# Moving weight loads, low-part splits and value products in a two-phase attention and mixture kernel

## The chip, the cores and the metric

One Trainium2 chip, one core of it. The metric is device time in microseconds of one execution of the whole kernel. Engines are TensorE (PE; PEld is its weight load), VectorE (DVE), ScalarE (ACT), GpSimd (POOL) and SyncE (SP), which issues most transfers (DMAs).

## The reference

Eight batches of 256 tokens, width 1024. A gated cross-attention (32 query heads in 8 groups that share a key and value head of width 32) and then a gated feed-forward with a mixture of 8 low-rank experts, two of them chosen per token:

```python
x = x + tanh(g_xattn) * attention(layernorm(x), ctx, ctx, Wq, bq, Wk, bk, Wv, bv, Wo, bo)
h = layernorm(x)
top2, chosen = top_k(h @ gate_w.T, 2)
w_full = softmax(top2) spread to the 8 experts
lora = sum over e of w_full[e] * (h @ lora_A[e].T) @ lora_B[e].T
x = x + tanh(g_ffn) * (h @ base_w.T + base_b + 2 * lora)
```

## The kernel before

All products keep float32 accuracy by a split: a tensor is rounded to a short format (`HI`, written by ScalarE) and the rest is kept as `LO` (written by VectorE or GpSimd: raw less hi), and each product is the sum of three, hi with hi, hi with lo and lo with hi. So each weight that arrives by DMA has a landing place (`RAW`), is copied to its hi part and then split into its lo part, before TensorE can use it in full.

There are two phases. The attention phase runs over the 8 batches (`all_batches`: the first, a loop over six, the last), and in each over 8 steps `s`, one per key head. A unit is one (batch, step). In step `s` TensorE makes the scores of the next unit (`scores`, L728, twice two groups; VectorE's `score_max`, L1209, must have emptied the bank), a query projection half (`q_proj`, L661), the value products of the unit before (`pv`, L759 and L763), a transpose of the next unit's negated maxima (`maxima_t`, L736), and this unit's transposed scores (`scores_t`, L746), and pieces of the next batch's key and value projection (`kv_piece`, L627 and L631). Queries and keys go out to DRAM (`queries_out`, `keys_out`) and come back stacked, hi and lo parts above each other in 96 rows (`queries_in`, `keys_in`, three transfers of 128 KB each into `Qstack` and `Kstack`). Two more rows of `Qstack`, the hi and lo parts of the maxima, come from ScalarE: `maxima_out` (L999) copies the transposed maxima to `mT`, and `maxima_in` (L1006) sends them there; `scores_t` waits for them (`m_ld`), so that its exponentials need no subtraction. The maxima themselves are split on VectorE by a small CAST (`mx`, L1221) and a subtraction (L1223). GpSimd adds the chunks of the exponentials (`add_chunks`, L544, a 128x512 sum, twice a step) and in steps 0 and 1 splits the next batch's ctx halves (`ctx_lo`, L535), which ScalarE copies first (`ctx_hi`).

Each engine runs its own instruction list in order, and the lists meet at semaphores. What stands where in a list is written out by hand. At the start the list of SP is the one that begins with `queries_out(0, 0)` (L377 on); ScalarE's has `w1_hi` of Wq's piece 2, then `k_hi(0, 1)`, `w1_hi` of piece 3 and `maxima_out(0, 0)`; VectorE's has `w1_lo` of piece 2, `k_lo(0, 1)` and then the first `score_max`. Wq and Wo share the place `W1`, each in four pieces of 256 columns (1 MB). In TensorE's list the first scores stand behind the key pieces, and `kv_piece(0, 4)` between the first unit's score groups waits for `k_lo(0, 1)`; the next unit's first scores wait for the maxima_out of the first (`mt_ok`).

In the last batch there is no next batch to prepare. Steps 4 to 7 hold the first half of the output projection instead (`first_o`, L794, 6 products in each of 8 slots: hi parts of Wo first, lo parts where they are made), and around them Wo is loaded piece by piece (`load_wo`, SP), copied (`w1_hi`, ScalarE, steps 1, 2, 4, 5) and split in 8 row groups of 128x1024 (`wo_lo`, L1237, VectorE, steps by `WO_ROWS`); the attention result comes back from DRAM and is copied (`y_hi`) and split (`y_lo`). At the end SP loads the bias, the rows of x and the feed-forward weights (`first_loads`, `load_wb`). The feed-forward phase then runs over 16 row groups without much change of its rhythm.

Of the kernel before, what the change touches and what calls it, by code (L numbers as in the profile page):

```python
# [83 lines left out]
def build(nc, x, ctxT, wq, wkv, wo, fwT, lbT, bq, bk, bv, bo, bb, gx, gf, out):  # L84
    ctx_ = ExitStack()
    with ctx_:
# [129 lines left out]
        wqlo_1b = sem("wqlo_1b")  # L216
        wohi_ok, wolo_ok = sem("wohi_ok"), sem("wolo_ok")
        wbhi_ok = [sem(f"wbhi_ok{i}") for i in range(N_WB)]
# [93 lines left out]
        Y_STEPS = (2, 5)  # L312
        YLO_STEPS = (3, 5)
        WO_ROWS = {0: (), 1: (), 2: (0, 1), 3: (2,), 4: (3,), 5: (), 6: (4,), 7: (5, 6, 7)}

# [5 lines left out]
        def _(sp):  # L321
# [57 lines left out]
            queries_in(0, 0)  # L379
            keys_out(0, 0)  # L380
            keys_in(0, 0)
            queries_in(0, 1)
            queries_out(0, 2)
            queries_out(0, 3)
            keys_out(0, 1)
            queries_in(0, 2)

# [19 lines left out]
            def first_loads(s):  # L407

                if s == 4:
                    sp.wait_ge(kv_full, KV_FILLS * B)  # L410
                    sp.dma_start(bias[:, 0, :], bo.to_broadcast([P, D])).then_inc(bias_ld, DMA)
                    sp.dma_start(bias[:, 1, :], bb.to_broadcast([P, D])).then_inc(bias_ld, DMA)
                    for a in range(2):
                        sp.wait_ge(k_st[a], DMA * B)
                    load_x1(0, 0)
                if s == 5:
                    load_wb(0)
                if s == 6:
                    load_wb(1)
                    for n in range(2):  # L420
                        sp.wait_ge(q_st[n], DMA * 4 * B)
                    load_x1(0, 1)
                    load_wb(WB_LB)
                if s == 7:
                    load_wb(2)
                    load_wb(3)

            def batch(b, first, last):
                for s in range(NKV):
                    u1 = unit_before(b, s, 1, first)  # L430
                    if last and s == 0:
                        load_wo(0)
                    if not (first and s == 0) and s <= XT_STEP:
# [19 lines left out]
                    if s == 1 and not last:  # L453
                        sp.wait_ge(kv_full, KV_FILLS * (b + 1))
                        load_ctx(b + 1, 1)
                        load_x(b + 1, 1)
                    if last and s == 0:
                        load_wo(1)
                        sp.wait_ge(kv_free, KV_FILLS * (B - 1) + 2)
# [6 lines left out]
                    if last and s == 4:  # L466
                        load_wo(3)
                    if u1:
                        store_y(*u1)
                    for q in q_made(b, s, last):  # L470
                        queries_out(*q)
                    if s == 3 and not last:
                        keys_out(b + 1, 0)
# [27 lines left out]
        def _(pool):  # L501
# [70 lines left out]
            w1_lo(3)  # L572

            def batch(b, first, last):
                for s in range(NKV):
# [5 lines left out]
                    if s < 2 and not last:  # L581
                        ctx_lo(b + 1, s)

            all_batches(pool, batch)


# [23 lines left out]
        def _(pe):  # L610
# [170 lines left out]
            def first_o(slot):  # L781
# [4 lines left out]
                for h, k, y_, w in order[6 * slot:6 * slot + 6]:  # L786
# [5 lines left out]
                    if w == LO and k % 2 == 0:  # L792
                        pe.wait_ge(wolo_ok, 4 * h + k // 2 + 1)
                    last = nc.tensor.matmul(pj[h][:], yhl[:, 0, y_, k, :], W1[w][:, k, h * 512:(h + 1) * 512],  # L794
# [26 lines left out]
            def batch(b, first, last):  # L821
                for s in range(NKV):
# [20 lines left out]
                    if s == XT_STEP and not last:  # L843
                        kv_piece(b + 1, s - 1)
                        x_transpose(b + 1, 2)
                        x_transpose(b + 1, 3)
                    if u1:
                        pv(*u1)
                    if last:
# [12 lines left out]
                        continue  # L862
                    if s < XT_STEP:
                        q_proj(b, s + AHEAD, 1)
                    elif s > XT_STEP:
                        q_proj(b + 1, s - XT_STEP, 1)
                    maxima_t(*n1)
# [93 lines left out]
        def _(act):  # L961
# [88 lines left out]
            w1_hi(wq_ld, 1, wqhi_ok[1])  # L1050
            for i in range(2, N_W1):
                act.dma_start(w1_columns(W1[RAW], i), w1_columns(wq, i)).then_inc(wq_ld[i], DMA)
            k_hi(0, 0)
# [104 lines left out]
        def _(dve):  # L1158
# [136 lines left out]
            def batch(b, first, last):  # L1295
                for s in range(NKV):
# [19 lines left out]
                    if s == 2 and not last:  # L1316
                        ln_stats(b + 1, 1)
                    if last and s == NKV - 1:
                        for n in WO_ROWS[s]:
                            wo_lo(n)  # L1320
                    if u1:
                        y_out(*u1)
                    if s == 1 and not last:
                        ln_stats(b + 1, 0)
                    if last and s < NKV - 1:
                        for n in WO_ROWS[s]:
                            wo_lo(n)
                    if last and s in YLO_STEPS:
                        y_lo(0, YLO_STEPS.index(s))
                    if last and s == NKV - 1:  # L1330
                        x_plus_bias(0, 0)
                    for q in q_made(b, s, last):
                        q_lo(*q)

# [176 lines left out]
```

## Time and profile before

| what | us |
|---|---|
| runs of the kernel | 993.79, 995.46, 996.85; median 995.46 |
| the profiled execution | 993.43, its span 991.6 |
| busy in the span: TensorE | 965.4 (97%) |
| VectorE | 659.3 (66%) |
| ScalarE | 304.3 (31%) |
| GpSimd | 244.2 (25%) |

The span is what the profiler records from the first to the last instruction; the execution's own time is 1.8 us longer. The attention phase takes the first 580 us or so, the feed-forward phase the rest. A busy share of TensorE counts overlapping products as busy, so waits are read from the rows that say what an engine stood idle for. In a row of the timeline the first figure is the start in us from the span's start, the second the duration, and the bracket the idle time ahead of it and what ended it.

### The profile page before, as it was taken

The numbers are of one execution on the slowest core, as the hardware profiler recorded it, in microseconds if no ns is written. First come the engines' busy times: TensorE is split into PE (matmuls) and PEld (weight loads), VectorE is DVE, ScalarE is ACT, GpSimd is POOL, SyncE is SP. The second block draws the span as 40 slices with busy tenths as digits, with TensorE's granted clock in tenths as the row PEclk, the third lists the DMA queues.
The fourth block names the chain that finished last, engine by engine and source line by source line (L and its number), as shares of the span: only waits on it lengthen the run. The fifth ranks groups of instructions, "written<-read, shape, count | busy, mean of one in ns | idle before, by whom it ended". The sixth has DMA issues, their size and how long they took to land.

```text
span 991.6 us, 19535 instructions
## 1 busy us (share of the span) xinstructions
PE 965.4 (97%) x7056; PEld 847.3 (85%) x7056; DVE 659.3 (66%) x1203; ACT 304.3 (31%) x563; POOL 244.2 (25%) x234
## 2 busy tenths in 40 slices
PE   8799999999999999999998899999999999999997
PEld 8788888888888888888876578999999999999997
DVE  6497787877977878779758996454454455544543
ACT  6254453443543534535435451011101111101100
POOL 3353443533534435335333331000000000000000
PEclk9899999999999999999999999999999999999999
DMA  9743553635546436355374741111111111111111
GB/s 305 225 151 124 174 160 108 197 96 171 159 122 183 147 107 197 96 173 159 121 223 152 244 162 64 64 64 64 63 63 63 45 45 58 49 57 63 63 43 43
DMA packets 97408, 120.70 MB, mean 122 GB/s; under 512 B 9312, under 2 KB 80096, under 8 KB 96864
## 3 DMA queue, kind: packets, MB, share of 16 engines
q1 hardware_dynamic: 92528, 117.50, 37.2%
q10 hardware_dynamic: 4848, 2.76, 1.0%
q8 instruction: 21, 0.34, 0.2%
q14 instruction: 11, 0.09, 0.0%
HBM read 81.96 MB, written 37.75 MB: 121 GB/s over the span
## 4 chain that ended last, share of the span: by engine, by line
PE 80%; DVE 14%; DMA 2%; issue 2%; ACT 1%; POOL 0%; ACTq 0%; SPq 0%; DVEq 0%; POOLq 0%
PE sc L777 16%; PE pj L661 14%; PE pj L908 13%; PE kvb L908 6%; PE sc L728 5%; PE pvb L759 5%; PE kvb L631 5%; PE tb L746 4%; DVE rsum L1229 3%; DVE negmax L1209 3%; PE kvb L627 2%; PE pvb L763 2%; DVE mx L1221 2%; PE pj L944 2%; DVE W_lo L1237 1%
## 5 line engine op out<-in xcount | busy, mean ns | idle before, releaser
L544 POOL TENSOR_TENSOR psum_k<-probT 128x512 f32<-128x512 f32 x128 | 166.1, 1300 | 309.7 <-ACT probT L990 309.7
L1209 DVE TENSOR_REDUCE negmax<-sc 128x2 f32<-128x512 f32 x256 | 164.7, 685 | 85.2 <-PE sc L728 84.9
L661 PE MATMUL pj<-xnT,W_hi 128*128 128x256 f32 x960 | 182.0, 288 | 0.0
L661 PEld LDWEIGHTS pj<-xnT,W_hi 128*128 128x128 f32 x960 | 148.1, 190 | 21.1 <-issue 20.1
L990 ACT ACTIVATE probT<-tb 128x512 f32<-128x512 f32 x256 | 137.3, 586 | 66.8 <-PE tb L746 66.8
L777 PE MATMUL sc<-W_hi,yhl 128*128 128x512 f32 x480 | 154.6, 398 | 0.0
L661 PE MATMUL pj<-xnT,W_lo 128*128 128x256 f32 x480 | 135.0, 281 | 0.0
L908 PE MATMUL pj<-Wb_hi,x2T 128*128 128x386 f32 x512 | 134.0, 342 | 0.0
L1229 DVE RECIPROCAL rsum<-pvb 128x256 f32<-128x256 f32 x64 | 111.8, 1747 | 1.9 <-PE pvb L763 1.9
L777 PEld LDWEIGHTS sc<-W_hi,yhl 128*128 128x128 f32 x480 | 90.0, 188 | 21.7 <-issue 0.4
L728 PE MATMUL sc<-Kstack,Qstack 96*128 96x256 f32 x512 | 90.9, 293 | 8.9 <-DMA Kstack<-k_scratch 4.9
L777 PE MATMUL sc<-W_lo,yhl 128*128 128x512 f32 x240 | 94.8, 395 | 0.0
L728 PEld LDWEIGHTS sc<-Kstack,Qstack 96*128 96x128 f32 x512 | 76.2, 191 | 21.5 <-DVE negmax L1209 9.9
L908 PEld LDWEIGHTS pj<-Wb_hi,x2T 128*128 128x128 f32 x512 | 93.3, 188 | 0.5
L590 POOL TENSOR_TENSOR veps<-mv,eps 128x1 f32<-128x1 f32 x16 | 5.2, 328 | 352.6 <-DVE mv L1350 352.6
L661 PEld LDWEIGHTS pj<-xnT,W_lo 128*128 128x128 f32 x480 | 91.2, 190 | 0.0
L746 PE MATMUL tb<-Qstack,Kstack 98*128 98x512 f32 x256 | 86.5, 419 | 3.6 <-DMA Qstack<-mT 3.6
L981 ACT ACTIVATE Qhl<-pj,bq_sb 128x256 fp32r<-128x256 f32 x64 | 30.4, 475 | 192.1 <-PE pj L661 188.6
L908 PE MATMUL pj<-Wb_lo,x2T 128*128 128x386 f32 x256 | 84.2, 338 | 0.0
L908 PE MATMUL kvb<-Wb_hi,x2T 128*128 128x388 f32 x256 | 67.8, 340 | 1.9 <-DVE x2T L1369 1.6
L759 PE MATMUL pvb<-probT,V 128*32 128x256 f32 x1024 | 68.6, 385 | 0.0
L1268 DVE TENSOR_TENSOR x<-x,bias 128x1024 f32<-128x1024 f32 x16 | 20.2, 1260 | 65.9 <-DMA x<-x 65.9
(146 smaller groups left out, 1533.9 us busy)
## 6 DMA issues: line engine op xcount, KB each, us to landing
Qstack<-q_scratch SPq DMA_DIRECT2D x192, 128.0 KB, 2.6
q_scratch<-Qhl SPq DMA_DIRECT2D x64, 256.0 KB, 2.1
xb<-x SPq DMA_DIRECT2D x16, 512.0 KB, 5.4
ctxb_raw<-ctxT SPq DMA_DIRECT2D x16, 512.0 KB, 4.9
yT_scratch<-y_sb SPq DMA_DIRECT2D x64, 128.0 KB, 1.8
yraw<-yT_scratch SPq DMA_DIRECT2D x16, 512.0 KB, 4.9
x<-x SPq DMA_DIRECT2D x16, 512.0 KB, 3.4
out<-x SPq DMA_DIRECT2D x16, 512.0 KB, 2.6
```

Of the source, the lines that this page charges most:

```text
L544: nc.gpsimd.tensor_tensor(psum_k[:, g, :], probT[:, s % 2, 0, g, :], probT[:, s % 2, 1, g, :], ALU.add).then_inc(pk_ok, 1)
L631: last = nc.tensor.matmul(kvb[:, c * KV:(c + 1) * KV], ctxb[x_][:, k, c * P:(c + 1) * P], Wkv[w][:, k, KV:2 * KV], **flags)
L661: last = nc.tensor.matmul(pj[m % 2][:, 0:T], W1[w][:, k, m * P:(m + 1) * P], xnT[:, h, k, :], start=k == 0 and w == HI and h == HI, stop=k ...
L728: last = nc.tensor.matmul(sc[f % 2][:, i * T:(i + 1) * T], Qstack[0:ROWS, s % AHEAD, 2 * pair + i, qc * P:(qc + 1) * P], Kstack[0:ROWS, s, ...
L746: nc.tensor.matmul(tb[f % 2][:], Kstack[0:ROWS_M, s, kc * P:(kc + 1) * P], Qstack[0:ROWS_M, s % AHEAD, 2 * pair:2 * pair + 2, :].rearrange ...
L759: nc.tensor.matmul(pvb[DH * g:DH * (g + 1), 0:T], V[:, kc, s * DH:(s + 1) * DH], probT[:, s % 2, kc, g, :], start=kc == 0, stop=kc == TC - 1)
L777: last = nc.tensor.matmul(sc[h][:], yhl[:, c, y_, k, :], W1[w][:, k, h * 512:(h + 1) * 512], start=k == 0 and y_ == HI and w == HI, stop=k ...
L908: last = nc.tensor.matmul(f_bank[g][:, 0:F_AT[g + 1] - F_AT[g]], x2T[:, a, k, :], Wb[w][:, k, F_AT[g]:F_AT[g + 1]], start=k == 0 and (a, w ...
L981: nc.scalar.activation(Qhl[:, m % AHEAD, HI, :], pj[m % 2][:, 0:T], ACT.Identity, bias=bq_sb[:, m:m + 1]).then_inc(qhi_ok, 1)
L990: nc.scalar.activation(probT[:, s % 2, kc, 2 * pair:2 * pair + 2, :].rearrange("p g t -> p (g t)"), tb[f % 2][:], ACT.Exp, scale=SCALE).th ...
L1209: nc.vector.tensor_reduce(negmax[:, s % 2, qc, 2 * pair:2 * pair + 2], sc[f % 2][:].rearrange("p (g k) -> p g k", g=2), axis=AX.X, op=ALU.max,
L1229: nc.vector.reciprocal(rsum[:], pvb[:, T:2 * T]).then_inc(rs_ok, 1)
```

## The change

At the start, ScalarE no longer issues Wq's pieces 2 and 3; SP does, piece 2 behind `keys_in(0, 0)` and piece 3 behind `keys_out(0, 1)`, and `queries_in(0, 1)` moves ahead of `keys_in(0, 0)`. In the loop, the second query half stands ahead of the value products on TensorE, VectorE's query split ahead of its reciprocal and product (`y_out`), and SP's `queries_out` ahead of `store_y`; the load of the second ctx half stands ahead of step 1's stack transfers. In the last batch, the four even row groups of Wo's lo part and both `y_lo` of the first rows go from VectorE to GpSimd, the odd ones are spread over steps 3, 5, 6 and 7, `load_wo(0)` stands behind step 0's stack transfers, and `load_wb(0)` and `load_wb(1)` wait for maxima rows first.

```diff
         wqlo_1b = sem("wqlo_1b")
-        wohi_ok, wolo_ok = sem("wohi_ok"), sem("wolo_ok")
+        wohi_ok, wolo_ok, wolo_pool = sem("wohi_ok"), sem("wolo_ok"), sem("wolo_pool")
         wbhi_ok = [sem(f"wbhi_ok{i}") for i in range(N_WB)]
...
         Y_STEPS = (2, 5)
-        YLO_STEPS = (3, 5)
-        WO_ROWS = {0: (), 1: (), 2: (0, 1), 3: (2,), 4: (3,), 5: (), 6: (4,), 7: (5, 6, 7)}
+        WO_DVE = {0: (), 1: (), 2: (), 3: (1,), 4: (), 5: (3,), 6: (5,), 7: (7,)}
+        WO_POOL = {1: 0, 3: 2, 5: 4, 6: 6}
+        Y_POOL = (2, 4)
...
             keys_out(0, 0)
+            queries_in(0, 1)
             keys_in(0, 0)
-            queries_in(0, 1)
+            load_w1(wq, 2, wq_ld)
             queries_out(0, 2)
...
             keys_out(0, 1)
+            load_w1(wq, 3, wq_ld)
             queries_in(0, 2)
...
                     load_x1(0, 0)
-                if s == 5:
-                    load_wb(0)
+                if s in (5, 6):
+                    sp.wait_ge(m_ld[s % 2], 2 * DMA * (4 * (B - 1) + s // 2 + 1))
+                    load_wb(s - 5)
                 if s == 6:
-                    load_wb(1)
                     for n in range(2):
...
                     u1 = unit_before(b, s, 1, first)
-                    if last and s == 0:
-                        load_wo(0)
+                    if s == 1 and not last:
+                        sp.wait_ge(kv_full, KV_FILLS * (b + 1))
+                        load_ctx(b + 1, 1)
                     if not (first and s == 0) and s <= XT_STEP:
...
                     if s == 1 and not last:
-                        sp.wait_ge(kv_full, KV_FILLS * (b + 1))
-                        load_ctx(b + 1, 1)
                         load_x(b + 1, 1)
                     if last and s == 0:
+                        load_wo(0)
                         load_wo(1)
...
                         load_wo(3)
-                    if u1:
+                    if u1 and last:
                         store_y(*u1)
...
                         queries_out(*q)
+                    if u1 and not last:
+                        store_y(*u1)
                     if s == 3 and not last:
...
+            def first_y_lo(c, small_done):
+
+                pool.wait_ge(mxlo_ok, small_done)
+                pool.wait_ge(yhi_ok, c + 1)
+                nc.gpsimd.tensor_tensor(yhl[:, c, LO], yraw[:, c], yhl[:, c, HI].bitcast(F32), ALU.subtract).then_inc(ylo_ok, 1)
+
+            def wo_lo(n, small_done):
+
+                h, k = n // 4, n % 4 * 2
+                hi, lo, raw = (W1[part][:, k:k + 2, h * 512:(h + 1) * 512] for part in (HI, LO, RAW))
+                if small_done:
+                    pool.wait_ge(mxlo_ok, small_done)
+                pool.wait_ge(wohi_ok, (h + 1) * N_W1 // 2)
+                nc.gpsimd.tensor_tensor(lo, raw, hi.bitcast(F32), ALU.subtract).then_inc(wolo_pool, 1)
+
...
                         ctx_lo(b + 1, s)
+                    if last and s in Y_POOL:
+                        first_y_lo(Y_POOL.index(s), unit(b, s) + 3)
+                    if last and s in WO_POOL:
+                        wo_lo(WO_POOL[s], unit(b, s) + 3 if s < NKV - 2 else 0)
...
                     if w == LO and k % 2 == 0:
-                        pe.wait_ge(wolo_ok, 4 * h + k // 2 + 1)
+                        pe.wait_ge((wolo_pool, wolo_ok)[k // 2 % 2], 2 * h + k // 4 + 1)
                     last = nc.tensor.matmul(pj[h][:], yhl[:, 0, y_, k, :], W1[w][:, k, h * 512:(h + 1) * 512],
...
                         x_transpose(b + 1, 3)
+                    if not last and s < XT_STEP:
+                        q_proj(b, s + AHEAD, 1)
+                    elif not last and s > XT_STEP:
+                        q_proj(b + 1, s - XT_STEP, 1)
                     if u1:
...
                         continue
-                    if s < XT_STEP:
-                        q_proj(b, s + AHEAD, 1)
-                    elif s > XT_STEP:
-                        q_proj(b + 1, s - XT_STEP, 1)
                     maxima_t(*n1)
...
             w1_hi(wq_ld, 1, wqhi_ok[1])
-            for i in range(2, N_W1):
-                act.dma_start(w1_columns(W1[RAW], i), w1_columns(wq, i)).then_inc(wq_ld[i], DMA)
             k_hi(0, 0)
...
                         ln_stats(b + 1, 1)
+                    if s == 1 and not last:
+                        ln_stats(b + 1, 0)
+                    if not last:
+                        for q in q_made(b, s, last):
+                            q_lo(*q)
                     if last and s == NKV - 1:
-                        for n in WO_ROWS[s]:
+                        for n in WO_DVE[s]:
                             wo_lo(n)
...
                         y_out(*u1)
-                    if s == 1 and not last:
-                        ln_stats(b + 1, 0)
                     if last and s < NKV - 1:
-                        for n in WO_ROWS[s]:
+                        for n in WO_DVE[s]:
                             wo_lo(n)
-                    if last and s in YLO_STEPS:
-                        y_lo(0, YLO_STEPS.index(s))
                     if last and s == NKV - 1:
                         x_plus_bias(0, 0)
-                    for q in q_made(b, s, last):
-                        q_lo(*q)
+                    if last:
+                        for q in q_made(b, s, last):
+                            q_lo(*q)
```

## Rows read from the trace of the kernel before

**Rows 1.** Timeline of the start, 25 to 44 us: start, duration, engine, line, what.

```profile
25.02 0.58 SPq L349 DMA_DIRECT2D k_scratch<-Khl  x1
...
30.92 2.29 DVE L1237 TENSOR_TENSOR W_lo<-W_raw,W_hi 128x2048 fp32r<-128x2048 f32 x1 [1.31 <-ACT W_hi L1021]
...
32.58 1.91 ACT L1021 ACTIVATE W_hi<-W_raw 128x2048 fp32r<-128x2048 f32 x1 [0.62 <-DMA W_raw<-wq]
...
32.75 1.25 SPq L358 DMA_DIRECT2D Kstack<-k_scratch  x3
...
33.13 0.48 DVE L1161 SCALAR_TENSOR_TENSOR Khl<-kvb,bk_sb,Khl 128x256 fp32r<-128x256 f32 x1
...
36.37 1.20 PE L728 MATMUL sc<-Kstack,Qstack 96*128 96x256 f32 x4 [4.92 <-DMA Kstack<-k_scratch]
...
42.67 0.27 ACT L999 ACTIVATE mT<-sc 16x128 f32<-16x128 f32 x1 [8.18 <-PE sc L736]
...
43.90 0.64 PE L728 MATMUL sc<-Kstack,Qstack 96*128 96x256 f32 x4
```

**Rows 2.** DMA issues of three stretches of the last batch: KB each, median us to landing.

```profile
W_raw<-wo SPq DMA_DIRECT2D x1, 1024.0 KB, 6.3
...
W_raw<-wo SPq DMA_DIRECT2D x1, 1024.0 KB, 7.2
...
k_scratch<-Khl SPq DMA_DIRECT2D x1, 256.0 KB, 2.4
```

**Rows 3.** Timeline of TensorE in the last batch.

```profile
511.02 0.73 PE L746 MATMUL tb<-Qstack,Kstack 98*128 98x512 f32 x2 [2.07 <-DMA Qstack<-mT]
...
534.14 1.10 PE L728 MATMUL sc<-Kstack,Qstack 96*128 96x256 f32 x4 [1.74 <-DVE negmax L1209]
...
543.23 0.95 PE L794 MATMUL pj<-W_hi,yhl 128*128 128x512 f32 x3 [1.85 <-DVE yhl L1237]
...
555.65 1.66 PE L794 MATMUL pj<-W_hi,yhl 128*128 128x512 f32 x6 [0.79 <-ACT W_hi L1021]
...
570.87 0.73 PE L746 MATMUL tb<-Qstack,Kstack 98*128 98x512 f32 x2 [1.23 <-DMA Qstack<-mT]
```

**Rows 4.** Busy time in one us: PE, PEld, DVE, ACT, POOL, clock, DMA share, GB/s.

```profile
513.00:514.00 1.00, 1.00 (x7) 1.00 (x6) 0.00 (x0) 0.00 (x0) 1.00 (x1) 0.50 1.11 246
```

**Rows 5.** Chain that ended last, around the last batch's start: start, us, what.

```profile
497.73 1.42 PE pj L661 x12
...
505.85 5.12 DMA Qstack<-mT
...
511.86 2.23 PE pj L661 x12
...
514.09 2.13 PE kvb L631 x12
```

**Rows 6.** Waits: engine line waited for, us in total, times, longest us.

```profile
ACT ctxb_hi L1021 <- DMA ctxb_raw<-ctxT: 4.8, 7, 0.9
```

**Rows 7.** Timeline of a batch in the loop, 175 to 202 us.

```profile
175.23 1.29 DVE L1209 TENSOR_REDUCE negmax<-sc 128x2 f32<-128x512 f32 x2 [1.69 <-PE sc L728]
...
178.45 0.17 DVE L1221 CAST mx<-negmax 128x8 fp32r<-128x8 f32 x1
...
183.56 0.64 ACTq L1006 DMA_DIRECT2D Qstack<-mT  x1
...
188.21 0.70 PE L746 MATMUL tb<-Qstack,Kstack 98*128 98x512 f32 x2
...
192.32 1.06 ACT L1021 ACTIVATE ctxb_hi<-ctxb_raw 128x1024 fp32r<-128x1024 f32 x1 [0.62 <-DMA ctxb_raw<-ctxT]
...
193.46 2.38 POOL L535 TENSOR_TENSOR ctxb_lo<-ctxb_raw,ctxb_hi 128x1024 fp32r<-128x1024 f32 x1 [0.39 <-ACT ctxb_hi L1021]
...
194.35 1.52 DVE L1221 CAST mx<-negmax 128x8 fp32r<-128x8 f32 x1
...
200.84 1.04 PE L728 MATMUL sc<-Kstack,Qstack 96*128 96x256 f32 x4
```

## Prediction

> **What bounds the kernel now.** I read the page's shares, then the waits engine by engine, then the timeline in three places: the start, one batch in the loop, the last batch. The reader is to see that TensorE is busy nearly throughout and waits in few places, so it sets the time, and only what makes it idle, or run at the lower clock after an idle, can be won. The feed-forward part behind 600 us is not touched.
>
> **The start.** TensorE's longest wait in the attention part is the 4.92 us ahead of the first scores; it ends with the Kstack transfers [rows 1]. The key half left for DRAM at 25.02, and Kstack could be issued only at 32.75 [rows 1]; a transfer of that size elsewhere landed in 2.4 us [rows 2]. The two 1 MB pieces of Wq that ScalarE had just issued were in its way. The change takes them out: 25.0 + 2.4 + 1.25 of issue gives 28.7, and Kstack lands before TensorE comes to it at 31.45 (36.37 less 4.92). That wait goes.
>
> What is late next: the Wq pieces. The orders of ScalarE and VectorE are unchanged there. On VectorE the split of piece 2 (2.29 us) stands ahead of the second key half (33.13, 0.48) and of every score maximum; on ScalarE the copy of piece 3 (1.91) stands ahead of the first maxima_out (42.67, 0.27) [rows 1]. TensorE's value products behind the first two score groups need that key half, and the next head's scores need that maxima_out. So I follow the pieces through SP's queue, which now issues them. Piece 2 goes out at 28.7, behind the Kstack transfers. A 1 MB piece issued behind three stack transfers landed 6.3 us after its issue, another 7.2 [rows 2]. With 6.3: landed 35.0, copied 36.9, split 39.2, key half 39.7, sent out by 40.3 (0.58, as at 25.02). Behind that piece 3 goes out, lands 46.6, is copied by 48.5, and maxima_out ends at 48.8. The next head's scores start there, against 43.90 [rows 1]: 4.9 later, less up to 0.4 if the key half leaves as early as it is ready (I take 4.7). The query transfers that SP issues between and behind the pieces are needed a step or more later and cost nothing. TensorE would stand from some 32.3 to 39.7 instead of 31.45 to 36.37, and once more for 2 us after its value products. After an idle of 2.07 us in the last batch [rows 3] the granted clock was 0.50 (1.2 instead of 2.4 GHz) [rows 4], and two groups of 12 products took 2.23 and 2.13 us where 12 take 1.42 [rows 5]: 1.5 us. This idle would be as long, but it is one case, so I add half, 0.7. Start: **+5.4 us**. Bounds: with 7.2 twice and the full 1.5, +7.8; with 2.4 twice, the row of a quarter of the size, -2.9. I stay with 6.3, the row with the same neighbours.
>
> **The loop.** Moving the value products behind the second query half leaves TensorE's sum ahead of maxima_t unchanged, and they wait for nothing there. VectorE's order (query split, then reciprocal and product) has the same sum too; where it now ends later, by 12 products at most (1.42), its idle ahead of the next maxima covers it (1.69 in the step shown [rows 7]), and in the steps without idle the value products are done before VectorE gets to them: nothing. What counts is the second ctx half, issued ahead of that step's six stack transfers instead of behind them. ScalarE waits for it 7 times, 4.8 us in all [rows 6]; in the batch shown 0.62, and GpSimd's ctx_lo behind it idles 0.39 first. VectorE's tiny CAST, 0.17 us in another step, then takes 1.52: from 194.35 to 195.87, and GpSimd's 193.46 + 2.38 ends at 195.84. VectorE is full in this step, and the scores at 200.84 take 1.04 where four such products take 0.64 [rows 7, 1]: TensorE waits 0.4 to 0.5. With ctx_lo 0.4 earlier nearly all of that goes: 0.43 x 7 = **-3.0 us**. The like stall one step earlier hangs on the first ctx half and stays. Bounds: -3.4 and, if the earlier 512 KB delay the maxima rows (their last issue at 183.56, needed at 188.21, so 4.65 later [rows 7]; with 1 MB ahead they took 5.12 [rows 5]), 0.5 x 7 = +3.5. With half the bytes ahead I take the gain.
>
> **The last batch.** Step 0: TensorE idles 2.07 us [rows 3] for the maxima rows that took 5.12 [rows 5]; the first Wo piece went out just ahead of them. It moves behind the step's six stack transfers. The wait goes (2.1) and the lower clock behind it (1.5): -3.6. The piece itself goes out some 3 us later, and its copy is wanted a step later: nothing. Steps 2 and 3: two W_lo splits stand ahead of the score maxima, and TensorE waits 1.74 ahead of the scores and 0.5 among them (1.10 instead of 0.64) [rows 3]. They go. VectorE still waits for ScalarE's copy of that query, so I keep 0.8; with the slow stretch behind this idle, again 1.5, the step gives -2.9. Step 4: 1.85 of waiting for yhl [rows 3]. The first Wo products also need the last query split, which stands behind one W_lo on VectorE that can meet a GpSimd chunk sum, so I count only -0.4: sum -6.9. Step 4's W_lo goes as well, but step 5 waits for the copy of Wo's last piece (0.79 at 555.65 [rows 3]); that piece goes out after the last query has gone to DRAM and back, so it moves by the same 6.9. TensorE arrives earlier and waits 1.5 to 2.5 there: no gain, and half of a slow stretch, +0.8. Steps 6 and 7: the last maxima rows (1.23 at 570.87 [rows 3]) stay late. The new waits of the two Wb loads are for rows of the head in work, which TensorE has used by then; they hold back nothing: 0. VectorE comes to the feed-forward part about 2 us earlier, but TensorE has hardly a wait there. Last batch: **-6.1 us**, bounds -8 and -3 (step 0 without its clock, and little else).
>
> **GpSimd's share.** What hides the four W_lo and two y_lo moved to it, 2.38 us each by its ctx_lo of the same shape [rows 7], is its idle between chunk sums; without it each costs up to 2.38 on the next value products. And a VectorE instruction stands until GpSimd's ends, as the CAST shows [rows 7]. The Trainium skill ("SBUF — State Buffer", Who interferes with whom) says that the two engines share a port pair under an exclusive lock, held for the whole instruction, and that a VectorE instruction with two SBUF inputs contends with a GpSimd one that reads SBUF; the CAST's 1.52 agrees. By that rule the moved splits would come back as VectorE time wherever both split at once. Five of the six wait for a step's CAST to be done, so I cost meetings at nothing beyond what step 4 keeps; the price otherwise is rival (c).
>
> **Sum.** +5.4 - 3.0 - 6.1 = -3.7 us. The profiled execution took 993.43 (span 991.6), 2.0 under the median of the runs, 995.46. It would become 989.7, the median **991.8**.
>
> **Rivals.** (a) *The start is simply won.* For it: nothing large is in flight any more. Against it: piece 2 goes out only at 28.7 and has a copy and a split behind it. Even with 2.4 us the start gives -2.9: total -12.0, 983.5. Chance 0.10, with landings between. (b) *The start takes everything*: 7.2 us twice and the lower clock, +7.8, total -1.3, 994.2. (c) *GpSimd's pieces hold VectorE.* In steps 3, 5 and 7 of the last batch a split of each can meet, 1.35 each as with the CAST (1.52 less 0.17), and all of it on TensorE's path: +4.0, total +0.3, 995.8. (b) and (c) lie within 0.3%, 0.31 together. (d) *Slower: the maxima rows in the loop.* The ctx half goes out just as ScalarE issues them, as Wo's piece did in the last batch. For it: 5.12 against 4.65; against it: half the bytes. The loop's -3.0 goes, and a stall of 0.5 in each of 7 batches makes the total +2.8, 998.3; from 0.53 us on it is past 0.3%. Chance 0.14. That a part does nothing (the value products' place, the waits of Wb) is in the forecast.
>
> **Numbers.** 0.3% (3.0 us) is about what a measurement of this kernel can tell from no change. The forecast, -3.1 to -9, has 0.45 and its own range 986.5 to 992.4; with (a) faster is 0.55, same 0.31, slower 0.14. The range takes in (b), (c) and the cheaper starts: 985.5 to 998.0.
>
> **What would show it.** Right: no wait of TensorE on Kstack, but idle until a key split near 39.7 and again until maxima_out near 48.8; ctx_hi without a DMA wait, and the scores one step after ctx_lo back at 0.64; no wait on the maxima rows in the last batch's step 0; a longer wait for the last Wo copy. Wrong: the next head's scores before 44; a stall unchanged in the loop, or a new one on maxima rows; Wq pieces landing in under 4 us or over 8, which moves the sum by more than the rest together.

## The result: 5 us slower, and the profile after

The changed kernel took 1001.09 us (median of 7, 999.28 to 1005.28) against 995.84 for the kernel before on the same chip: ratio 1.0057, interval 1.0044 to 1.0070. The forecast was 991.8, at most 998.0. The profiled execution took 1000.49, span 998.7, against 993.43 and 991.6; TensorE is busy for 96% of it. The profiled execution of before lies 2 to 2.5 under its medians (995.5 to 996), so differences of two profiles and differences of medians differ by about that.

The time moved in three places. The first x_transpose of step 4 comes at 85.74 in batch 0 (before 75.60: +10.1), at 479.83 in batch 6 (before 471.91: +7.9), and the end of the span is 7.1 later. So the way to that point of batch 0 (the start, and the first steps with the loop's new order) cost 10.1, six batches of the loop gave 2.2, and the last batch and what follows gave 0.8. The forecast had +5.4, -3.0 and -6.1.

The start after, from the timelines of SP, ScalarE, VectorE and TensorE (start, us, engine, line, out<-in, count, idle before and what ended it); it answers to [rows 1].

```profile
27.98 1.25 SPq L359 DMA_DIRECT2D Kstack<-k_scratch  x3
29.28 0.58 SPq L329 DMA_DIRECT2D W_raw<-wq  x1
29.90 1.14 SPq L365 DMA_DIRECT2D q_scratch<-Qhl  x2
31.87 0.71 PE L752 MATMUL sc<-Kstack,Qstack 96*128 96x256 f32 x4
37.36 1.91 ACT L1045 ACTIVATE W_hi<-W_raw 128x2048 fp32r<-128x2048 f32 x1 [7.92 <-DMA W_raw<-wq]
39.30 2.29 DVE L1259 TENSOR_TENSOR W_lo<-W_raw,W_hi 128x2048 fp32r<-128x2048 f32 x1 [9.35 <-ACT W_hi L1045]
41.51 0.48 DVE L1183 SCALAR_TENSOR_TENSOR Khl<-kvb,bk_sb,Khl 128x256 fp32r<-128x256 f32 x1
42.14 0.55 PE L655 MATMUL kvb<-Wkv_hi,ctxb_hi 128*128 128x256 f32 x1 [9.56 <-DVE Khl L1183]
42.63 0.62 SPq L329 DMA_DIRECT2D W_raw<-wq  x1
50.60 1.91 ACT L1045 ACTIVATE W_hi<-W_raw 128x2048 fp32r<-128x2048 f32 x1 [10.97 <-DMA W_raw<-wq]
52.42 0.25 ACT L1023 ACTIVATE mT<-sc 16x128 f32<-16x128 f32 x1
52.81 0.71 PE L752 MATMUL sc<-Kstack,Qstack 96*128 96x256 f32 x4 [3.27 <-DMA Qstack<-q_scratch]
```

The first scores start at 31.87 without a wait. But piece 2 landed 8.1 us after its issue (29.28 to 37.36), the second key half was split only by 42.0, and TensorE stood 9.56 us. Piece 3 went out behind it, landed 8.0 later, and the next head's scores start at 52.81 instead of 43.90. The releaser named there is a stack transfer, but that head's stacks had gone out at 25.89; what was ready last is mT, at 52.67.

Windows of the same stretch: start:end length, busy time of PE, PEld, DVE, ACT and POOL, granted clock, DMA share, GB/s. Behind both stalls the clock is at the lower level, as in [rows 4] (0.50 is 1.2 GHz; 0.57 is a mean over a window with both levels). The third window is of the kernel before, behind its wait of 4.92 on Kstack: it stood at the lower level there too, so of the two stretches after only the second is new.

```profile
42.00:46.00 4.00, 3.86 (x18) 3.90 (x19) 1.69 (x3) 0.00 (x0) 0.00 (x0) 0.50 0.61 159
54.00:58.00 4.00, 4.00 (x23) 4.00 (x23) 2.24 (x6) 0.00 (x0) 3.15 (x1) 0.57 0.37 144
38.00:39.00 1.00, 1.00 (x6) 1.00 (x6) 0.53 (x1) 0.00 (x0) 1.00 (x1) 0.50 1.05 384
```

The loop after, the place of [rows 7]: ScalarE no longer waits for a transfer ("issue" only), and ctx_lo idles 0.27 instead of 0.39; yet the CAST still takes 1.45, and scores one step later still take 1.10.

```profile
201.45 1.06 ACT L1045 ACTIVATE ctxb_hi<-ctxb_raw 128x1024 fp32r<-128x1024 f32 x1 [0.50 <-issue]
202.59 2.39 POOL L540 TENSOR_TENSOR ctxb_lo<-ctxb_raw,ctxb_hi 128x1024 fp32r<-128x1024 f32 x1 [0.27 <-ACT ctxb_hi L1045]
203.56 1.45 DVE L1243 CAST mx<-negmax 128x8 fp32r<-128x8 f32 x1
209.92 1.10 PE L752 MATMUL sc<-Kstack,Qstack 96*128 96x256 f32 x4
```

The last batch after, answering to [rows 3]: TensorE's waits, SP's queue, ScalarE's copy of Wo's last piece.

```profile
529.73 1.10 PE L752 MATMUL sc<-Kstack,Qstack 96*128 96x256 f32 x4 [0.49 <-DVE negmax L1231]
537.63 0.55 SPq L329 DMA_DIRECT2D W_raw<-wo  x1
538.92 0.43 SPq L365 DMA_DIRECT2D q_scratch<-Qhl  x1
545.70 1.27 SPq L371 DMA_DIRECT2D Qstack<-q_scratch  x3
547.49 1.54 SPq L365 DMA_DIRECT2D q_scratch<-Qhl  x1
552.55 0.55 SPq L329 DMA_DIRECT2D W_raw<-wo  x1
560.33 1.91 ACT L1045 ACTIVATE W_hi<-W_raw 128x2048 fp32r<-128x2048 f32 x1 [8.70 <-DMA W_raw<-wo]
562.29 2.92 PE L818 MATMUL pj<-W_hi,yhl 128*128 128x512 f32 x6 [7.18 <-ACT W_hi L1045]
576.97 0.64 PE L787 MATMUL pvb<-psum_k,ones 128*32 128x256 f32 x8 [1.71 <-POOL psum_k L549]
```

The wait of before on the maxima rows in step 0 is gone, that on the score maxima is 0.49 instead of 1.74. In their place stands one wait of 7.18 us, in step 5, for Wo's last piece.

And SP's queue in the same part before:

```profile
529.31 0.55 SPq L328 DMA_DIRECT2D W_raw<-wo  x1
533.52 0.34 SPq L364 DMA_DIRECT2D q_scratch<-Qhl  x1
536.65 1.27 SPq L370 DMA_DIRECT2D Qstack<-q_scratch  x3
546.49 0.55 SPq L328 DMA_DIRECT2D W_raw<-wo  x1
```

### The profile page after: what moved, and what is told of

Read it like the earlier page. It is cut to its first block, busy times and chain, and to the rows that moved or that the text cites. A ratio compares the mean times of both kernels' runs of the same rounds, so it can differ in the third digit from the quotient of the medians.

```text
span 998.7 us, 19540 instructions
## 1 busy us (share of the span) xinstructions
PE 960.7 (96%) x7056; PEld 844.3 (85%) x7056; DVE 652.0 (65%) x1197; ACT 314.6 (32%) x563; POOL 259.4 (26%) x240
## 4 chain that ended last, share of the span: by engine, by line
PE 79%; DMA 8%; DVE 8%; SPq 2%; issue 2%; POOL 1%; ACT 1%; ACTq 0%; DVEq 0%
PE sc L801 17%; PE pj L932 14%; PE pj L685 12%; PE kvb L932 7%; PE sc L752 5%; PE tb L770 5%; PE pvb L783 4%; PE kvb L655 4%; PE kvb L651 3%; DVE negmax L1231 2%; DMA q_scratch<-Qhl 2%; DMA Qstack<-mT 2%; PE pvb L787 2%; DVE rsum L1251 2%; PE pj L968 2%
## 5 line engine op out<-in xcount | busy, mean ns | idle before, releaser
L685 PE MATMUL pj<-xnT,W_hi 128*128 128x256 f32 x960 | 176.7, 282 | 0.0
```

Source lines behind the costliest of these rows:

```text
L685: last = nc.tensor.matmul(pj[m % 2][:, 0:T], W1[w][:, k, m * P:(m + 1) * P], xnT[:, h, k, :], start=k == 0 and w == HI and h == HI, stop=k ...
```

## Experiments

Theory ahead of them: the start's 10 us are the pieces' landings in front of small work, and the last batch's gain was real but spent again on SP's in-order queue. Rival: the start cost 5.4 as forecast, and the rest went to GpSimd's splits holding VectorE.

**1. The start undone.**

```diff
+            for i in range(2, N_W1):
+                act.dma_start(w1_columns(W1[RAW], i), w1_columns(wq, i)).then_inc(wq_ld[i], DMA)
...
-            queries_in(0, 1)
             keys_in(0, 0)
-            load_w1(wq, 2, wq_ld)
+            queries_in(0, 1)
...
-            load_w1(wq, 3, wq_ld)
```

> The changed kernel with its first part alone undone: Wq pieces 2 and 3 go out on ScalarE's queue again, and SyncE's order of the first transfers is the old one. Theory: the start costs about 10 us (the first x_transpose of step 4 of batch 0 came at 85.74 instead of 75.60), the loop gives 2.2 and the last batch under 1. Then this kernel is 2.5 to 5 us faster than the kernel before (991 to 993.5), some 8 to 10 below the changed one. Rival: the start costs the 5.4 of the forecast, and the rest was lost later (GpSimd's splits holding VectorE). Then it stays at the time of before, 995.5 to 996.

Measured 989.98, ratio 0.9949 (0.9931 to 0.9967). The start is worth 1.0057 less 0.9949, 10.8 us, somewhat more than the 8 to 10 expected; the rival is out. In the traces the first x_transpose of batch 0 comes at 74.61 instead of 85.74.

**2. Wo's pieces 2 and 3 behind the query writes.**

```diff
-                    if last and s == 2:
-                        load_wo(2)
-                    if last and s == 4:
-                        load_wo(3)
...
                     for q in q_made(b, s, last):
                         queries_out(*q)
+                    if last and s in (2, 3):
+                        load_wo(s)
```

> The changed kernel with Wo's pieces 2 and 3 moved in SyncE's queue: each goes out directly behind the q_scratch write of its step (steps 2 and 3) instead of ahead of it (step 2) and behind the last Qstack loads (step 4). Theory: TensorE's wait of 7.18 us on the copy of Wo's last piece in step 5 is SyncE's in-order queue; the piece goes out some 8 us earlier, the wait falls under 1 us, and the slow products behind it go as well: 7 to 8.5 us below the changed kernel, 992.5 to 994, that is 2 to 3.5 faster than before. Rival: the wait only changes its name, because GpSimd's W_lo splits or the copy on ScalarE come no earlier; then the time is within 2 us of the changed kernel, 999 to 1001.

Measured 994.18, ratio 0.9984 (0.9969 to 0.9998): 7.3 us (1.0057 less 0.9984) under the changed kernel. SP and ScalarE in its last batch:

```profile
537.14 0.43 SPq L365 DMA_DIRECT2D q_scratch<-Qhl  x1
537.62 0.55 SPq L329 DMA_DIRECT2D W_raw<-wo  x1
540.03 1.27 SPq L371 DMA_DIRECT2D Qstack<-q_scratch  x3
543.97 0.34 SPq L365 DMA_DIRECT2D q_scratch<-Qhl  x1
544.36 0.55 SPq L329 DMA_DIRECT2D W_raw<-wo  x1
551.91 1.92 ACT L1043 ACTIVATE W_hi<-W_raw 128x2048 fp32r<-128x2048 f32 x1
```

Query 6 is through DRAM in 2.9 us (537.14 to 540.03) instead of 6.8 (538.92 to 545.70), the last piece goes out at 544.36 instead of 552.55, its copy waits for nothing, and TensorE no longer waits for that copy; near the end its wait for a W_lo of GpSimd grows from 0.56 to 1.55. The order of SP's queue was the cause. Of the 8.2 us by which the piece goes out sooner, 3.5 are query 7's earlier write (543.97 instead of 547.49), behind the shorter trip of query 6, and 4.7 the piece's own place (0.4 behind that write instead of 5.1); no run has one of the two alone.

**3. Small work first** (ScalarE, VectorE, then step 0 of ScalarE and of GpSimd).

```diff
-            w1_lo(3)
...
-            w1_hi(wq_ld, 2, wqhi_ok[2])
             k_hi(0, 1)
-            w1_hi(wq_ld, 3, wqhi_ok[3])
             maxima_out(0, 0)
             maxima_in(0, 0)
+            w1_hi(wq_ld, 2, wqhi_ok[2])
...
-            w1_lo(wqhi_ok[2], 1, 2, wqlo_ok[2])
...
             maxima(0, 0)
+            w1_lo(wqhi_ok[2], 1, 2, wqlo_ok[2])
...
+                    if first and s == 0:
+                        w1_hi(wq_ld, 3, wqhi_ok[3])
...
+                    if first and s == 0:
+                        w1_lo(3)
```

> The changed kernel with the orders of ScalarE, VectorE and GpSimd at the start changed: second key half, score maxima and the first maxima_out go ahead of the copy and the split of Wq piece 2, and the copy and the split of piece 3 stand in step 0 of batch 0, behind its exponentials and its chunk sums. SyncE's order stays as changed. Theory: the 10 us at the start are the pieces' landings (8.1 and 8.0 us) in front of small work that doesn't need them; with the small work ahead, the wait on Kstack stays gone and the two stalls go too, but the projection of query 4 waits 1 to 3 us for piece 2: the start becomes 2 to 5 us shorter than before, the whole 4.5 to 8 us faster than before (988 to 991.5). Rival: the pieces' traffic itself slows the small transfers whatever the order, and the start stays at +3 or worse: 996 or more.

Measured 998.72, ratio 1.0027 (1.0012 to 1.0042): a miss. Only 3 us of the start came back. The time lies in the rival's range, but not for its reason: the first scores started at 32.99 without a wait on Kstack, so the small transfers were not what cost. TensorE, GpSimd and VectorE:

```profile
44.88 0.56 PE L686 MATMUL pj<-xnT,W_hi 128*128 128x256 f32 x2 [4.67 <-DVE W_lo L1261]
55.82 4.53 POOL L554 TENSOR_TENSOR W_lo<-W_raw,W_hi 128x2048 fp32r<-128x2048 f32 x1 [1.11 <-ACT W_hi L1046]
55.94 4.42 DVE L1245 CAST mx<-negmax 128x8 fp32r<-128x8 f32 x1
62.72 0.38 PE L761 MATMUL sc<-ident,mx 128*16 128x128 f32 x1 [5.05 <-DVE mx L1247]
```

The first maxima transpose came 4.3 earlier than before (38.02, 42.36), but query 4's projection then needed piece 2 itself: issued at 30.25, it was landed, copied and split by 44.8. And GpSimd's 4.53 us split, moved into step 0 by this edit, held VectorE's 0.17 us CAST for 4.42: the mechanism of rival (c), in a place of my own making.

**4, 5, 9. The loop's part alone, and its halves alone**, all on the kernel before. The ctx half (4 and 5):

```diff
+                    if s == 1 and not last:
+                        sp.wait_ge(kv_full, KV_FILLS * (b + 1))
+                        load_ctx(b + 1, 1)
                     if not (first and s == 0) and s <= XT_STEP:
...
                     if s == 1 and not last:
-                        sp.wait_ge(kv_full, KV_FILLS * (b + 1))
-                        load_ctx(b + 1, 1)
                         load_x(b + 1, 1)
```

The value products (4 and 9), with the query split and the store of y moved as in the change:

```diff
+                    if not last and s < XT_STEP:
+                        q_proj(b, s + AHEAD, 1)
+                    elif not last and s > XT_STEP:
+                        q_proj(b + 1, s - XT_STEP, 1)
                     if u1:
                         pv(*u1)
...
-                    if s < XT_STEP:
-                        q_proj(b, s + AHEAD, 1)
-                    elif s > XT_STEP:
-                        q_proj(b + 1, s - XT_STEP, 1)
                     maxima_t(*n1)
```

> The kernel before with the loop's part alone: second ctx half issued ahead of its step's stack transfers, value products behind the second query half, query split ahead of reciprocal and product, store of y behind the query write. Theory: 2.2 to 3.0 us faster than before (992.8 to 993.6), from the stall one step after GpSimd's second ctx_lo. Rival: the 2.2 us seen in the loop came with the changed start (other phase of the transfers) and the part does nothing: within 0.7 of before.

> The kernel before with one line of the loop's part: the second ctx half goes out ahead of step 1's stack transfers; the value products, the query split and the store of y stay where they were. The loop's part as a whole made 0.994 of before (6 us). Theory of the forecast: all of it hangs on GpSimd's second ctx_lo starting earlier, and the value products' place is worth nothing, so this gives 5 to 6.5 us less than before. Rival: the stall needs both, because VectorE's order decides when the maxima are ready; then this gives half or less, 0 to 3 us.

> The kernel before with the loop's other half alone: value products behind the second query half, query split ahead of reciprocal and product, store of y behind the query write; the second ctx half goes out where it did. The forecast put this at nothing. Theory now: it is the larger half. Behind the 32-column products TensorE's first two projection products took 0.34 us instead of 0.24 from start to start, and that exit falls on the small transpose instead; a step with it took 7.80 instead of 7.89 us and 9.21 instead of 9.32. Six to seven steps in each of 7 batches: 3 to 4 us less than before (0.996 to 0.997). Rival: the place only helps because the ctx half is early, and alone it is within 1 us of before.

Measured: both 989.50, ratio 0.9940 (0.9920 to 0.9961); ctx half 992.01, 0.9962 (0.9949 to 0.9975); products 992.88, 0.9982 (0.9962 to 1.0002), which alone can't be told from no change. None of the three met its theory: both together gave more than 2.2 to 3.0 us, the ctx half less than 5 to 6.5, the products less than 3 to 4. Time from one maxima transpose to the next, worked out from the traces, mean over six batches:

```
step             0     1     2     3     4     5     6     7     sum
before          7.94  7.89  8.35  8.33  8.43  9.33  7.89  7.89  66.05
ctx half        7.93  7.90  8.35  8.18  8.44  9.32  7.89  7.89  65.90
products        7.81  7.91  8.43  8.83  8.46  9.21  7.80  7.79  66.24
both            7.81  7.92  8.34  8.30  8.44  9.21  7.80  7.79  65.62
```

The products' new place takes 0.09 to 0.13 off each of steps 0, 5, 6 and 7, 0.44 a batch (step 4 has no projection to put in front). The steps 0, 5, 6 and 7 are as short in the changed kernel and in every other profile here with the new place. Alone, the place loses the gain in step 3: there ScalarE waited 15.1 us in all for ctx halves, against 4.8 before [rows 6]. The line below is of ScalarE's waits with the products' place alone (us in total, times, longest); behind them TensorE waits 3.6 us in all for ctx_lo.

```profile
ACT ctxb_hi L1023 <- DMA ctxb_raw<-ctxT: 15.1, 7, 3.3
```

So it may be that the early ctx half pays for what the new place would cost in step 3. That is not shown: this profiled execution took 997.15, 4.3 over the median of its kernel, and by the ratios the two halves simply add (3.8 and 1.8 against 6.0).

Where the 0.1 lies is seen in TensorE's timeline, first of before, then with both halves:

```profile
226.53 0.40 PE L661 MATMUL pj<-xnT,W_hi 128*128 128x256 f32 x2
226.77 0.28 PE L661 MATMUL pj<-xnT,W_lo 128*128 128x256 f32 x1
...
228.34 0.61 PE L763 MATMUL pvb<-psum_k,ones 128*32 128x256 f32 x8
228.89 0.50 PE L661 MATMUL pj<-xnT,W_hi 128*128 128x256 f32 x2
229.23 0.28 PE L661 MATMUL pj<-xnT,W_lo 128*128 128x256 f32 x1
```

```profile
227.36 0.61 PE L766 MATMUL pvb<-psum_k,ones 128*32 128x256 f32 x8
227.91 0.28 PE L739 MATMUL sc<-ident,mx 128*16 128x128 f32 x1
```

Two projection products take 0.24 from start to start (226.53 to 226.77), but 0.34 right behind the 32-column products (228.89 to 229.23). With the new order the 16-column transpose follows the eight sums, at the same 0.55 behind their start as the projection did, and no projection pays the 0.10. The Trainium skill ("TensorEngine Tiling (Array Packing)", Key Properties) says that changing the tiling mode drains TensorE. The 0.10 agrees with it. Whether it is such a drain, and why the transpose hides it, no run here shows.

**6. Piece 2 without the query writes beside it.**

```diff
             load_w1(wq, 2, wq_ld)
-            queries_out(0, 2)
-            queries_out(0, 3)
             keys_out(0, 1)
             load_w1(wq, 3, wq_ld)
+            queries_out(0, 2)
+            queries_out(0, 3)
```

> The changed kernel with the q_scratch writes of queries 2 and 3 behind Wq piece 3 instead of behind piece 2. In the changed kernel piece 2 landed 8.1 us after its issue, with 512 KB of those two writes in flight beside it. Theory: the forecast's 6.3 us came from a case with less beside it, and the two writes make up the difference; here piece 2 lands within 6.8 us, the second key half comes 1.3 to 2 us earlier, and the time falls by 1 to 3 us against the changed kernel (998 to 1000). Rival: the Kstack transfers ahead of the piece set it, or a piece simply takes 8 us here; then it lands at 7.7 us or later, and the time is within 1 us of the changed kernel or above.

Measured 997.26, ratio 1.0010 (0.9998 to 1.0022). SP and ScalarE:

```profile
29.38 0.58 SPq L329 DMA_DIRECT2D W_raw<-wq  x1
35.85 1.91 ACT L1045 ACTIVATE W_hi<-W_raw 128x2048 fp32r<-128x2048 f32 x1 [6.70 <-DMA W_raw<-wq]
```

Piece 2 was there 6.5 us after its issue, 1.6 sooner than in the changed kernel and close to the 6.3 of the forecast. The two writes, 512 KB behind the piece on the same queue, had cost the rest. Piece 3 still took 7.4 (issued at 41.12, its copy starts at 48.52), with the two writes now behind it. The next head's scores start 2.1 sooner (50.73), the first x_transpose 2.5 (83.23), and behind the second stall, 2.69 us here, the granted clock stayed at 1.00 (2.4 GHz). The whole gained 4.7 us (1.0057 less 1.0010); where the other 2 lie stays open.

**7. Experiments 1 and 2 together**, with the two diffs shown there.

> The changed kernel with the start undone and with Wo's pieces 2 and 3 behind their step's q_scratch writes: the two single edits measured so far, together. Theory: the two losses are independent (11.1 us at the start, 6.9 in the last batch), so the sum holds: 982.5 to 984, that is 12 to 13.5 us less than before. Rival: the last batch's gain depends on the shift of the start (another phase of the transfers), then 985 to 988.

Measured 983.12, ratio 0.9865 (0.9849 to 0.9882): the two losses add.

**8. The order of Wo's pieces without GpSimd's share**: the kernel of experiment 4 with the edit of experiment 2 and with piece 0 behind step 0's stacks.

```diff
-                    if last and s == 0:
-                        load_wo(0)
...
                     if last and s == 0:
+                        load_wo(0)
                         load_wo(1)
```

> The kernel before with the loop's part and with the order of Wo's pieces alone (piece 0 behind step 0's stack transfers, pieces 2 and 3 behind their step's q_scratch writes); every W_lo and y_lo split stays on VectorE, and the Wb loads wait for nothing. Theory A: in the last batch both count; without GpSimd's share the two splits ahead of the score maxima and the wait on yhl stay, so it ends 2.5 to 4 us above the kernel that has the share too: 985.5 to 988. Rival B: GpSimd's share is worth nothing, since its splits hold VectorE on the ports as long as VectorE's own took: within 1 us of that kernel, 982.5 to 984.5. Rival C: the order of Wo's pieces is worth nothing without the share: 988.5 to 990, like the loop's part alone.

Measured 985.21, ratio 0.9882 (0.9864 to 0.9900), 2.1 above experiment 7: between A and B, the intervals overlap. TensorE has the waits back that GpSimd's share removes:

```profile
527.27 1.10 PE L728 MATMUL sc<-Kstack,Qstack 96*128 96x256 f32 x4 [0.72 <-DVE negmax L1209]
535.57 2.90 PE L794 MATMUL pj<-W_hi,yhl 128*128 128x512 f32 x6 [2.62 <-DVE yhl L1237]
```

**10, 11. Piece 2 early**, on the kernel of experiment 2: out at 13.85 us (13.68 in 11), behind the second Wkv piece. The diff is that of 11; in 10, piece 3 goes out directly behind keys_out(0, 0).

```diff
             load_wkv(1)
+            load_w1(wq, 2, wq_ld)
...
             keys_in(0, 0)
-            load_w1(wq, 2, wq_ld)
+            load_w1(wq, 3, wq_ld)
...
             keys_out(0, 1)
-            load_w1(wq, 3, wq_ld)
```

> The changed kernel with Wo's pieces 2 and 3 behind their step's q_scratch writes, and a third way for the start: Wq piece 2 goes out on SyncE's queue directly behind the second Wkv piece (some 13 us, where the queue is free until 19), piece 3 directly behind the first k_scratch write, ahead of the stacks; ScalarE's and VectorE's orders as in the kernel before. Theory: the harm at the start is only that the pieces go out late, not that SyncE issues them; with piece 2 landed by 25 its copy and split find it there, the first scores come at 32 to 34 instead of 36.37, and nothing stalls behind them: 2 to 4 us below the kernel with the start undone (983.1), 979 to 981. Rival: the megabytes hold the first q_scratch and Qstack transfers instead, the first scores come at 36 or later, and the time is 983 to 987.

> The kernel with piece 2 early, with one line moved: Wq piece 3 goes out behind the Kstack transfers instead of ahead of the stacks. In the run before, piece 3 went out at 28.30 and Kstack at 31.27 landed only at 39.5, with TensorE waiting 7.67 us. Theory: it was piece 3 alone that held Kstack; piece 2, long landed, holds nothing. Then Kstack lands by 33, the wait falls below 2 us, piece 3 lands near 39 with only its copy ahead of the first maxima_out, and the kernel takes 978 to 981, below the 983.1 with the start undone. Rival: whatever is in flight at 28 to 33 us (the query writes, piece 2's tail) holds Kstack too; the wait stays above 4 us and the time at 983 or more.

Measured 987.09, ratio 0.9920 (0.9907 to 0.9933), and 982.39, ratio 0.9863 (0.9843 to 0.9882). The first is the rival's case; TensorE:

```profile
39.52 1.20 PE L750 MATMUL sc<-Kstack,Qstack 96*128 96x256 f32 x4 [7.67 <-DMA Kstack<-k_scratch]
```

In the second, the first scores wait 2.29 and the next head's 2.31, for mT behind the copy of piece 3:

```profile
34.02 0.71 PE L750 MATMUL sc<-Kstack,Qstack 96*128 96x256 f32 x4 [2.29 <-DMA Kstack<-k_scratch]
42.23 0.71 PE L750 MATMUL sc<-Kstack,Qstack 96*128 96x256 f32 x4 [2.31 <-ACT mT L1021]
```

Together 4.6, where the kernel before waits 4.92 [rows 1]. Neither theory held in full, and the time is not told from experiment 7's. This kernel and that of experiment 7 are the fastest, some 13 us under the one before.

**12. The Wb loads without their waits**, on experiment 7.

```diff
                 if s in (5, 6):
-                    sp.wait_ge(m_ld[s % 2], 2 * DMA * (4 * (B - 1) + s // 2 + 1))
                     load_wb(s - 5)
```

> The kernel with the start undone and Wo's pieces behind the query writes (983.1), with the two new waits of the Wb loads taken out. Theory (the forecast's): they are for rows that were used long before, and hold back nothing: within 1 us, 982.5 to 984. Rival: they hold the store of y and with it VectorE in steps 5 and 6; then 1 to 3 us less, 980 to 982.

Measured 983.76, ratio 0.9879 (0.9863 to 0.9896): within 1 us, as forecast.

## Why the prediction was wrong

**The start (+5.4, was +10.8).** The chain was the forecast's, link by link: no wait on Kstack, a stand until the second key half, another until the first maxima_out. The step that failed is the term "with 6.3: landed 35.0": the pieces landed after 8.1 and 8.0. That is outside its own bound of 7.2, which rival (b) uses too, and 8.1 is over the 8 that it had named as a sign of being wrong. For piece 2 the reason is that the query transfers "between and behind the pieces" were taken to "cost nothing": by experiment 6 two of them cost it some 1.6 of the 1.8 us. The row of 6.3 did not have the same neighbours: the write of 256 KB behind that piece came 4.2 us later (529.31, 533.52), here 512 KB follow at once (29.28, 29.90). For piece 3 the same experiment explains 0.6 of 1.7; the rest stays open. So the next scores came 8.9 late (52.81 less 43.90), not 4.7. Of the other 1.9 of the 10.8, 1.6 stand behind the second stall, at the lower clock: from those scores to the next copy of mT it took 6.00 us (52.81 to 58.81) instead of 4.44 (43.90 to 48.34). The forecast had halved this term to 0.7; its full 1.5 was right.

**The loop (-3.0, alone 6.0 faster).** The sign held; the working did not. The ctx half gave 0.15 a batch in the profile, not 0.43, and the score group at [rows 7] kept its stall. "The value products' place: nothing" failed: the steps are 0.43 a batch shorter with it, in the profile with both halves, though alone its gain is not clear of no change. Rival (d) showed as 1.0 us of TensorE's waits on the maxima rows in the whole loop. The medians (3.9 for the ctx half) say more than the profiles (1.5 by the spans, 991.6 and 990.1); part of that is the profiled execution of before, which lies under its medians, and the rest stays open. That the sign came out is luck: the stall that the forecast priced is still there.

**The last batch (-6.1, was about 0).** Experiments 1 and 4 differ by this part alone: 989.98 and 989.50. The gains came: from the maxima transpose of its head 0 to that of its head 6, TensorE took 44.73 instead of 52.08 (510.11 to 554.84; 502.51 to 554.59), 7.35 against the 6.9 summed. The step that failed is "it moves by the same 6.9": counted from head 0's transpose, Wo's last piece went out at 42.44 instead of 43.98, 1.5 sooner, and the 7.18 us wait took everything back. With two splits gone, VectorE has query 6 ready sooner (26.3 behind head 0's transpose instead of 31.0), so its write goes out 1.3 us behind Wo's piece 2 instead of 4.2 (538.92 less 537.63; 533.52 less 529.31), shares the queue with that megabyte and takes 6.8 instead of 3.1; query 7's write, the stack loads and the last piece stand behind it. Order alone repairs it (experiment 2). But the moved splits are not the only way into this meeting. In experiment 4, where every split of the last batch is still VectorE's, piece 2 goes out later (29.0 behind head 0's transpose instead of 26.8), the write stands as close behind it, and it takes 6.9:

```profile
527.44 0.55 SPq L328 DMA_DIRECT2D W_raw<-wo  x1
528.73 0.43 SPq L364 DMA_DIRECT2D q_scratch<-Qhl  x1
535.62 1.27 SPq L370 DMA_DIRECT2D Qstack<-q_scratch  x3
```

So the trap is the place of piece 2 ahead of the write; the kernel before missed it by some 3 us (4.2 less 1.3).

Of the 3.6 for piece 0's place in step 0, I can't say that they are due to it: in experiment 4 the piece goes out where it did, and step 0 is as short (6.95 instead of 9.07 between the transposes), while a wait of 1.77 on the rows stands in step 1.

**GpSimd's share.** With the right order of the pieces it is worth about 2.1 by the medians of experiments 7 and 8, which their intervals can't tell from nothing. Its price, which the forecast set at nothing, is seen near the end: a chunk sum of 1.28 alone took 2.24 beside VectorE's W_lo (4.48 for two), and TensorE waited 1.71 for it. The Trainium skill ("SBUF — State Buffer", Who interferes with whom) has the two engines share a port pair under a lock; this meeting and the 4.42 us CAST of experiment 3 agree.

## What to carry to other kernels

A transfer's landing time belongs to its queue at that moment: cost a moved megabyte with everything issued behind it as well as ahead of it, and let small round trips that others wait for go out ahead of it. When an engine is made faster, follow the transfers that it will trigger sooner and see what they now meet; the queue that issues them has to move as well, or the gain is waited away behind it. An order on TensorE is not free to choose: here leaving 32-column products for full-width ones had a price, and it added up over a loop.

## What the hardware showed that I had not expected

- Leaving 32-column products for full-width ones cost TensorE 0.10 us (0.34 instead of 0.24 for two products); a 16-column transpose behind them hid it.
- A write of 256 KB took 6.8 us (6.9 in experiment 4) 1.3 behind a megabyte on the same queue, 3.1 at 4.2 behind it, and 2.9 just ahead of it.
- A 4.53 us split of GpSimd held a VectorE CAST of 0.17 us for 4.42.
